# Slot loads moved to GpSimd, token norms paired over two engines, and one VectorE operation reordered

**Profiler page.** One profiled execution on the slowest core, in us unless ns is written; L12 is line 12 of the kernel. 1 busy time (PEld: TensorE's weight loads), 2 busy tenths in 40 slices (PEclk: granted clock), 3 DMA queues, 4 the chain that ended last, 5 costly groups with the idle time before them and its releaser, 6 DMA issues.

```text
span 213.3 us, 4977 instructions
## 1 busy us (share of the span) xinstructions
PE 196.4 (92%) x1522; PEld 141.9 (67%) x1522; DVE 164.0 (77%) x527; ACT 117.9 (55%) x186; POOL 141.4 (66%) x176
## 2 busy tenths in 40 slices
PE   0987999999999999998999999999999999999940
PEld 0955444444444445877879899999999889776730
DVE  0898599999999999776877776757667884768840
ACT  2369688888888888747135243333545334644400
POOL 2569979589877444904959788888788710276773
PEclk9999999999999999999999999999999999999997
DMA  5989999999100500010124132240413114366421
GB/s 161 370 249 344 308 277 278 256 274 267 52 0 7 189 0 0 3 62 0 30 73 126 46 130 68 83 123 25 123 50 121 57 53 124 105 192 180 145 93 40
DMA packets 24700, 27.11 MB, mean 127 GB/s; under 512 B 2644, under 2 KB 23080, under 8 KB 24682
## 3 DMA queue, kind: packets, MB, share of 16 engines
q1 hardware_dynamic: 22730, 22.40, 37.6%
q0 software_dynamic: 1680, 4.22, 5.4%
q10 hardware_dynamic: 272, 0.26, 0.5%
HBM read 12.65 MB, written 13.76 MB: 124 GB/s over the span
## 4 chain that ended last, share of the span: by engine, by line
PE 66%; DVE 14%; issue 5%; SPq 5%; DMA 4%; ACT 2%; POOL 1%; POOLq 1%; DVEq 0%; ACTq 0%
PE ps L1062 27%; PE ps L1175 23%; PE ps L1151 4%; PE ps L1315 3%; SPq L345 3%; DMA p_lo<-sorted_rows 2%; SPq L346 2%; DMA xr<-in_x_dram 2%; DVE stat L654 2%; PE ps L1094 2%; PE ps L1077 2%; PE ps L1185 2%; PE ps L1195 1%; PE ps L1289 1%; POOL out_dram L490 1%
## 5 line engine op out<-in xcount | busy, mean ns | idle before, releaser
L1175 PE MATMUL ps<-cT_hi,p_hi 128*128 128x256 f16 x208 | 56.0, 272 | 0.0
L1175 PE MATMUL ps<-cT_hi,p_lo 128*128 128x256 f16 x194 | 52.8, 272 | 0.0
L1175 PE MATMUL ps<-cT_lo,p_hi 128*128 128x256 f16 x194 | 52.8, 272 | 0.0
L394 POOL TENSOR_TENSOR p_lo<-prob,p_hi 128x1024 f16<-128x1024 f32 (+1 forms) x12 | 25.5, 2128 | 16.5 <-ACT p_hi L542 16.4
L469 POOL TENSOR_SCALAR stage<-stage 128x512 f32<-128x512 f32 x16 | 23.9, 1493 | 17.8 <-ACT prob L570 10.3
L537 ACT ACTIVATE prob<-ps,nbias 128x2048 f32<-128x2048 f32 (+1 forms) x13 | 25.6, 1967 | 11.6 <-DVE nbias L740 8.7
L490 POOL DMA_INDIRECT out_dram<-p_lo x19 | 18.8, 990 | 19.7 <-DVE p_lo L980 16.0
L737 DVE TENSOR_REDUCE smax<-ps 128x1 f32<-128x2048 f32 (+1 forms) x12 | 27.5, 2289 | 2.5 <-PE ps L1094 2.2
L757 DVE TENSOR_TENSOR p_lo<-prob,p_hi 128x1024 f16<-128x1024 f32 (+2 forms) x15 | 28.4, 1896 | 1.1 <-ACT p_hi L542 1.1
L542 ACT ACTIVATE p_hi<-prob 128x2048 f16<-128x2048 f32 (+1 forms) x13 | 24.8, 1909 | 0.4
L1062 PE MATMUL ps<-yT_hi,cT_hi 128*128 128x512 f16 (+1 forms) x88 | 22.6, 379 | 0.0
(11 more groups left out here) (183 smaller groups left out, 457.1 us busy)
## 6 DMA issues: line engine op xcount, KB each, us to landing
sorted_rows<-empty SPq DMA_DIRECT2D x4, 2201.5 KB, 22.9
stage<-in_L_ffn_expert_w_t_dram SPq DMA_DIRECT2D x8, 512.0 KB, 4.1
p_lo<-sorted_rows SPq DMA_DIRECT2D x19, 129.5 KB, 2.4
xr<-in_x_dram SPq DMA_DIRECT2D x3, 512.0 KB, 6.5
ctx<-in_ctx_dram SPq DMA_DIRECT2D x1, 1536.0 KB
stage<-in_ctx_t_dram SPq DMA_DIRECT2D x1, 768.0 KB, 8.8
stage<-in_ctx_t_dram SPq DMA_DIRECT2D x1, 577.0 KB, 9.5
xr<-in_x_dram SPq DMA_DIRECT2D x2, 256.0 KB, 4.3
```

The costliest lines, as they stand in the source:

```text
L394: nc.gpsimd.tensor_tensor(p_lo[:, bass.ds(j, 1), POOL_T:T].rearrange("p a t -> p (a t)"), prob[:, b, POOL_T:T], p_hi[:, bass.ds(j, 1), POO ...
L1175: ins = nc.tensor.matmul(ps[:, C_BANKS[b], 0:D], left[0:right.shape[0], j, bass.ds(i * P, P)], right, start=j == 0 and m == 0, stop=j == N ...
```

**Starting point.**

| what | before |
|---|---|
| median of 3 runs | 214.84 us (214.74 to 215.0) |
| profiled execution: its own time | 215.45 us |
| profiled execution: span | 213.3 us |
| mean granted TensorE clock | 0.994 |
| TensorE matmul busy | 196.4 us (92%) |
| VectorE busy | 164.0 us (77%) |
| GpSimd busy | 141.4 us (66%) |
| ScalarE busy | 117.9 us (55%) |

**Task.**

```python
a = softmax(einsum('bed,btd->bet', ctx, layernorm(x)), axis=-1)   # over the tokens
x = x + tanh(g_xattn[0]) * einsum('bet,bed->btd', a, ctx)
y = layernorm(x)
idx = argmax(y @ gate_w + gate_b, axis=-1)                        # one expert per token
sel = (y @ expert_w[idx]) + expert_b[idx]
x = x + tanh(g_ffn[0]) * (sel @ out_w + out_b)
```

**Patch.** Five of the 19 slot loads (every second one of the slot order from the fourth to the twelfth) are issued by GpSimd, between its last scatter and its first store, and SyncE issues the other fourteen. Of each pair of token tiles that is transposed together ScalarE now norms the even one and GpSimd the odd one, and the transposes of a pair wait for both. ScalarE copies the first transposed pair ahead of the second root. VectorE works out the first token tile's two factors of the second norm ahead of the last low half of the last probability tile. The 24 transposes that TensorE runs while it waits for the first tokens become 20.

```diff
--- before.py
+++ after.py
@@ -284,6 +284,8 @@
 
             return wT[:, n, part, :, :] if below(n, WU) else wT_late[part][:, :, bass.ds((n - WU) * P, P)]
 
+        aside = turns[3:12:2]
+
         block = stack.enter_context(nc.Block())
 
         @block.sync
@@ -341,7 +343,7 @@
 
             sp.wait_ge(slot_row_ready, 2)
             sp.wait_ge(sorted_out, 16 * NT)
-            for s in turns:
+            for s in [s for s in turns if s not in aside]:
                 row = nc.sync.value_load(slot_row[0:1, s:s + 1], min_val=0, max_val=EMPTY0)
                 sp.dma_start(srt[:, s, :], sorted_rows[bass.ds(row, P), :]).then_inc(slot_loaded[s], 16)
             sp.wait_ge(out_stored, 16 * NSL)
@@ -368,7 +370,7 @@
             def norm_tiles(g):
 
                 pool.wait_ge(nmr_done, min(g, len(SETS) - 1) + 1)
-                for i in range(XG * g + 2, XG * (g + 1)):
+                for i in range(XG * g + 1, XG * (g + 1), 2):
                     nc.gpsimd.tensor_scalar(ynorm[:, i, :], xt[:, i, :], rs[:, i:i + 1], nmr[:, i:i + 1],
                                             ALU.mult, ALU.add).then_inc(y_pool, 1)
 
@@ -485,6 +487,12 @@
             for i in range(NT - 3, NT):
                 scatter(i)
 
+            pool.wait_ge(slot_row_ready, 2)
+            pool.wait_ge(sorted_out, 16 * NT)
+            for s in aside:
+                row = nc.gpsimd.value_load(slot_row[0:1, s:s + 1], min_val=0, max_val=EMPTY0)
+                nc.gpsimd.dma_start(srt[:, s, :], sorted_rows[bass.ds(row, P), :]).then_inc(slot_loaded[s], 16)
+
             for n, s in enumerate(turns):
                 pool.wait_ge(o_done, n + 1)
                 nc.gpsimd.indirect_dma_start(out_rows, bass.IndirectOffsetOnAxis(ap=srt_id[:, s, R_ID:R_ID + 1], axis=0),
@@ -504,7 +512,7 @@
             def norm_tiles(g):
 
                 act.wait_ge(nmr_done, min(g, len(SETS) - 1) + 1)
-                for i in range(XG * g, XG * g + 2):
+                for i in range(XG * g, XG * (g + 1), 2):
                     nc.scalar.activation(ynorm[:, i, :], xt[:, i, :], ACT.Identity, bias=nmr[:, i:i + 1],
                                          scale=rs[:, i:i + 1]).then_inc(y_act, 1)
 
@@ -515,8 +523,8 @@
 
             root(0)
             norm_tiles(0)
+            group_high(0)
             root(1)
-            group_high(0)
             group_high(1)
             norm_tiles(1)
             group_high(2)
@@ -987,8 +995,8 @@
                 residual_scale(s, u)
 
             residual(0, 0)
+            residual_scale(0, 0)
             prob_low(NF, REST, 0, slice(4 * P, T))
-            residual_scale(0, 0)
             residual(1, 1)
             residual_scale(1, 1)
             y2T_low(0, 0)
@@ -1039,11 +1047,8 @@
                 bank = ps[:, Y_BANKS[n], :]
                 if n >= 4:
                     pe.wait_ge(tr_lo_done, n - 3)
-                g = n // 2
-                if n % 2 == 0:
-                    pe.wait_ge(y_act, 2 * g + 2)
-                else:
-                    pe.wait_ge(y_pool, 2 * g + 2)
+                pe.wait_ge(y_act, n + 1)
+                pe.wait_ge(y_pool, n + 1)
                 for k in range(KD):
                     for h in range(2):
                         ins = nc.tensor.transpose(bank[:, (2 * k + h) * P:(2 * k + h + 1) * P],
@@ -1106,7 +1111,7 @@
 
             pe.wait_ge(ident_ready, 1)
             pe.wait_ge(x_first, 16)
-            keep_warm(24)
+            keep_warm(20)
             transposes(0)
             transposes(1)
             first_half(0, 0)
```

**Forecast.** The prediction took TensorE to set the time from the first score tiles to the fold products, and GpSimd's stores to set the end; -0.15 + 0.45 - 0.75 = -0.45 us gave 214.4 us, range 213.8 to 215.1.

**Outcome.** The edit cost 0.66% of the run time.

The changed kernel takes 216.30 us (median of 6 runs, 215.93 to 216.55) against 214.85 us before: 1.45 us more, ratio 1.0066, 95% interval 1.0053 to 1.0079. It is 0.7% slower, and the interval lies wholly above 1. The traced execution is the lowest of the six, 215.93 us. I had forecast 214.4 us with at most 215.1, so the time lies outside the range and on the other side.

What follows compares the result with a forecast made beforehand.

Steps and rivals of the forecast that it cites:

- the front: Before the score loop: earlier transposes let the product behind VectorE's first subtraction start at about 19.3 us, not 19.45: -0.15 us.
- the middle: At tile 0's logits: VectorE waits for the first tile's root and does two factors before its subtraction: +0.45 us.
- the tail: The 19 stores: fewer SyncE loads remove the largest gap, before the eighth store; first store no earlier: -0.75 us.
- little would be absorbed: Middle, behind tile 0's logits: little of their delay of about 0.45 us is absorbed, so +0.45 us counts.
- The strongest way to a slower time: Tail: five loads of 2.3 us each on GpSimd push the first store and all stores back 1.5 us, to 215.8 us.

**Why the prediction was wrong.**

The forecast was the sum of three terms: -0.15 us in the front, +0.45 in the middle, -0.75 in the tail, 214.4 us in all. The kernel took 216.3, 1.45 us more than before. The main causes are the reordered factors (+0.54 us) and GpSimd's longer final drain (+0.41 us), with about +0.2 us from the front, and nothing on the other side. These three, read from the traces, make 1.15 us. The traced execution of the changed kernel, the lowest of its six, lay 1.08 us above the median before; the 0.37 us by which the median of the six lies above that execution stay unassigned.

- **Middle, right.** The forecast said that VectorE, made to wait for the first tile's root before a subtraction of 1.7 us, would start tile 1's residual later, and that tile 0's logits would follow, since ScalarE copies tile 0's transposes behind tile 1's norm. TensorE's wait there went from 0.17 to 1.61 us while its wait of 0.68 us ahead of the first transposes vanished; the logits came 0.54 us later, against 0.45 forecast. With this reordering alone the kernel took 215.91 us against 215.05 (ratio 1.0043, 1.0008 to 1.0078), and with it alone undone in the changed kernel the ratio fell from 1.0066 to 1.0042. That little would be absorbed held as well: from the logits to the first store it is 86.2 to 86.3 us in the kernel before, in the changed one, with this reordering alone, and with it alone undone.
- **Tail, the step that failed.** The forecast took the 0.67 us by which the gap ahead of the eighth store exceeded the usual 0.30, and some hundredths of smaller gaps, as a cost of the kernel that five loads on another engine would remove (-0.75 us in the sum). It was a cost of one execution. That profiled execution took 215.45 us, 0.6 us over the median of 214.84, and this stood in the table of the times before. In it one slot load landed 4.6 us after its issue, and VectorE idled 0.98 us for it just before it finished the eighth slot; in the seven other traces the slowest of SyncE's slot loads took 3.2 to 4.2 us. With only the factors reordered, and with only the front changed, all 19 loads still on SyncE, the kernel needed 23.26 and 23.50 us from the first store to the last, not 24.06, so there was almost nothing to win; with five loads on GpSimd it was 23.29 to 23.46.
- **Tail, the term that was missing.** The sum ended with the last store's start and carried the stretch behind it over unchanged. Behind it GpSimd drains, and that drain ends the program, 1.8 us after SyncE has seen all stores land (2.2 us in the changed kernel). It ends 0.08 us later for each slot load that GpSimd issued: 4.15, 4.24, 4.56 and 4.96 us from the last store to the end with none, one, five and ten loads. With the five loads alone the kernel took 215.45 us against 215.05 (ratio 1.0016, 1.0004 to 1.0027); with one load, 214.90 against 214.93. The strongest way to a slower time that the forecast named, five loads of 2.3 us that hold up the first store, did not occur: the loads cost 1.15 us each and were done 3.9 us before it. The room for them was less than forecast, though: of GpSimd's 13.5 us of idle time the first 4.2 went by before the first load could start.
- **Front, wrong in sign.** The forecast, -0.15 us, counted on the transposes starting half a microsecond earlier and took VectorE's chain as fixed. They did start earlier (9.23 us against 9.71). But the change also puts ScalarE's second root behind its first copy, and that copy waits for TensorE. VectorE's next step idled 0.25 us for that root in the changed kernel and 0.71 us with the front alone changed, where it had not idled before. Counted from VectorE's second pair of token statistics, the score loop began 0.2 us later with this front (20.40 and 20.41 us in two traces) than with the old one (20.19 to 20.21 us in four); in one more trace of either front the first transposes ran slower, and it was 20.85 and 20.77 us. With the front alone the kernel took 215.38 us against 215.05, an interval that just includes no change (0.9996 to 1.0029). The order of root and copy was not run by itself, nor were the four transposes fewer, so their shares are read from the rows only.

The loads moved as the Trainium skill says of transfers issued from GpSimd ("DMA: Bandwidth & Descriptors", section "SWDGE vs HWDGE vs iDMA"): their descriptors are made in software, direct or indirect. The trace agrees in its queues (packets, MB, share of 16 engines). Before:

```profile
q1 hardware_dynamic: 22730, 22.40, 37.6%
q0 software_dynamic: 1680, 4.22, 5.4%
```

After, the loads have gone from the hardware queue to the software queue, the one whose engine drains last:

```profile
q1 hardware_dynamic: 22010, 21.74, 36.6%
q0 software_dynamic: 1920, 4.89, 6.5%
```

**What to carry to other kernels.**

Before a gap in one trace is priced, compare that execution's own time with the median: here the excess of 0.6 us was most of the 0.75 us expected in the tail. A sum that ends with the last visible operation misses the rows of the program's end; where GpSimd's drain closes the kernel, as here, moving transfers to GpSimd has a price per transfer (0.08 us here) even when the engine has idle time for them. And putting a short step ahead of a long one on an engine pays only if its input is there: here VectorE waited 0.42 us for the root and then worked 0.3 us on the two factors, and the long subtraction and everything behind it moved.

**What the runs showed of the hardware.**

GpSimd's final drain ended 0.08 us later for each slot load it issued (one, five and ten were measured), and 1.8 us (35 transfers issued by GpSimd) to 2.6 us (45) after SyncE had seen the last store land.

The transposes at the front do not run at one pace. Those of the first two token pairs took 1.04 us before and 1.87 us with the front alone changed, while the granted clock is shown as 1.00 in both. The first warm-up transposes start 0.21 us apart in both traces, the last of these token transposes 0.11 us apart before and still 0.22 us with the front alone changed. Timeline of TensorE before:

```profile
9.71 1.04 PE L1049 MATMUL ps<-ident,prob 128*128 128x128 f32 x8
```

With the front alone changed:

```profile
9.35 1.87 PE L1046 MATMUL ps<-ident,prob 128*128 128x128 f32 x8
```

Executions with the same front therefore differ by some tenths of a microsecond before the score loop: 21.04 to 21.59 us from the first warm-up transpose with the old front, 21.38 to 21.86 with the new one.
